# The last experts by token pairs, and an attention that begins with the keys of the first pair

### What does this kernel compute?

```python
x = L0_attn_x                                   # (4, 1024, 128)
x = x + 0.5 * ffn(layernorm(x))
x = x + attention(layernorm(x))
x = x + 0.5 * ffn(layernorm(x))
...
# ffn: h = x @ W_in + b_in; softmax gate, the top 2 of 8 experts;
# mid = relu(h @ W1[e] + b1[e]) (512 wide); sum of route * (mid @ W2[e] + b2[e]); @ W_out + b_out
# attention: 16 heads of 8, scores * rel_emb[clip(|i - j|, 0, 16)], causal mask, softmax, @ V, @ Wo + bo
```

### Which lines change?

Four things are changed together. The second chunk's experts 5, 6 and 7 are done as six units of two token tiles each: experts 5 to 7 for the first pair, then 5 to 7 for the second pair; their f32 buffer is doubled in its width. All twelve projections of the first chunk run beside these six units, and the first pair's normalisation, turn and split beside the last three. The attention's events begin when the first pair's keys are projected and spread; the second pair's normalisation, turn, projections, values and the spreading of its keys are events inside the attention's list, as are the other pairs of the odd keys, spread by GpSimd. The normalisation of the softmax is done by VectorE alone: turn in blocks of 32 by 32, reciprocal, product, turn back. Products with the values are issued two at a time.

```diff
+        SPLIT = 5
+        FFN_UNITS = {1: [(0, e, 0, TPC) for e in range(EXPERTS)] + [(1, e, TPC, TPC) for e in range(SPLIT)]
+                        + [(1, e, t0, TPC // 2) for t0 in (TPC, TPC + TPC // 2) for e in range(SPLIT, EXPERTS)],
+                     2: [(c, e, *CHUNKS[2][c]) for c in range(2) for e in range(EXPERTS)]}
+        NARROW = EXPERTS + SPLIT
+        HALF_DONE = NARROW + EXPERTS - SPLIT
+        LAST_UNIT = len(FFN_UNITS[1]) - 1
...
+            for q, (c, e, _, _) in enumerate(FFN_UNITS[n]):
+                up(q)
...
+                if n == 1 and q >= NARROW:
+                    attn_pe_project(pe, 2 * (q - NARROW))
+                if q:
+                    down(q - 1)
...
+                if n == 1 and q >= NARROW:
+                    attn_pe_project(pe, 2 * (q - NARROW) + 1)
+                if n == 1 and q == LAST_UNIT:
+                    attn_pe_input(pe, 1)
+            down(len(FFN_UNITS[n]) - 1)
...
+                        if q == HALF_DONE + 1:
+
+                            dve.wait_ge(f["added"], HALF_DONE)
+                            small = dve_layer_norm(dve, TPC, TPC // 2, a["xn_ready"])
...
+                attn_dve_project(dve, EVEN)
+                attn_dve_keys(dve, 0, EVENS)
+                add(LAST_UNIT)
...
+        LATE_INPUT = {0: [("L2", 3)], 2: [("L2", 2)], 3: [("L2", 1), ("KA", 4)], 4: [("L2", 0), ("KA", 5)],
+                      5: [("IT", 2), ("ITA", 2)], 6: [("ITD", 2), ("KA", 6)], 7: [("P", 0), ("PA", 0), ("KA", 7)],
+                      8: [("PD", 0), ("KB", 0)], 9: [("P", 1), ("PA", 1), ("KB", 1)], 10: [("PD", 1), ("KB", 2)],
+                      11: [("P", 2), ("PA", 2)], 12: [("PD", 2), ("KB", 3)], 13: [("P", 3), ("PA", 3)],
+                      14: [("PD", 3), ("KB", 4)], 15: [("V2", 2), ("V2A", 2)], 16: [("KB", 5)], 18: [("KB", 6)],
+                      19: [("KB", 7)], 22: [("KB", 8)], 23: [("KB", 9)], 24: [("KB", 10)], 25: [("KB", 11)],
+                      29: [("KB", 12)], 30: [("KB", 13)], 31: [("KB", 14)], 32: [("KB", 15)]}
...
-        PV_LAG = 3
+        PV_LAG, PV_BATCH = 2, 2
...
+                if t % 2 == 0 and n == 0 and u == 0:
+                    if 2 * t < len(STAGES):
+
+                        pe.wait_ge(a["pr_done"], EVEN + g + 1)
+                        pe.wait_ge(a["k_second" if g else "k_first"], 2 * max(g, 1))
+                    else:
+                        pe.wait_ge(a["k_ready"], 4 * g + 4)
...
+        def normalise(dve, i):
+
+            blocks = turned.rearrange("p (c r) -> p c r", r=32)
+            dve.wait_ge(a["cs_ready"], i + 1)
+            yield from gap(dve, dve.transpose(turned, cs[:, i % 2, :]))
+            yield from gap(dve, dve.reciprocal(rec[:], blocks[:, :, HD]))
+            yield from gap(dve, dve.tensor_tensor(blocks[:, :, 0:HD], blocks[:, :, 0:HD],
+                                                  rec[:].unsqueeze(2).to_broadcast([P, 4 * QS, HD]), ALU.mult))
+            if i:
+                dve.wait_ge(a["o_full"], i)
+            dve.transpose(ctxn, turned).then_inc(a["ctxn_ready"], 1)
```

More of the change, by code:

```diff
@@ L361, in build, with units_back, units_of @@
                  2: ((0, 2, "act", "pool"), (2, 4, "dve", "dve"))}
[L363 to L368, removed]
+        SPLIT = 5
[5 more added lines that the diff above has]
+        LAST_UNIT = len(FFN_UNITS[1]) - 1
+        def units_back(n, q):
+            return 1 if n == 1 and q <= NARROW else 2
+        def units_of(n, q, first, last):
+            width = P * FFN_UNITS[n][q][3]
+            start = width * (q % 2) if width < CHUNK else 0
+            return mid32[:, first:last, start:start + width]
         def wait_part(engine, n, kind, q, k):
@@ L428, in bias_sum, with up @@
                 reader[6] = (f["b2_added"], c + 1)
-            def up(c, e):
-                cols, width = tokens_of(n, c), width_of(n, c)
+            def up(q):
+                c, e, t0, tiles = FFN_UNITS[n][q]
+                cols, width = slice(P * t0, P * (t0 + tiles)), P * tiles
                 if n == 1 and c == 0 and e % EPP == 0:
@@ L454, in down @@
                     for ht in range(first, last):
-                        for t in range(CHUNKS[n][c][1]):
+                        for t in range(tiles):
                             o, cols = bank[4 + s][:, P * t:P * (t + 1)], slice(P * t, P * (t + 1))
@@ L540, in ffn_act @@
                 act_fold(act, 0)
-            for c in range(CH):
-                for e in range(EXPERTS):
-                    s, q = e % 2, c * EXPERTS + e
+            for q, (c, e, _, tiles) in enumerate(FFN_UNITS[n]):
+                    s, width = q % 2, P * tiles
                     if n == 1 and c == 0 and e in NEXT_PIECE:
@@ L573, in ffn_act @@
                             act.wait_ge(f["mid32_ready"], q * HT + last)
-                            act.activation(mid_hi[:, s, first:last, 0:width], units_of(n, c, q, first, last),
+                            act.activation(mid_hi[:, s, first:last, 0:width], units_of(n, q, first, last),
                                            ACT.Identity).then_inc(f["hi_act"], 1)
@@ L586, in ffn_act @@
                             attn_act_input(act, 0)
[L587 to L592, removed]
+                        if q >= NARROW:
+                            attn_act_project(act, 2 * (q - NARROW))
+                            attn_act_project(act, 2 * (q - NARROW) + 1)
+                        if q == LAST_UNIT:
+                            attn_act_input(act, 1)
         def dve_ffn_hidden(dve, n, c):
@@ L652, in ffn_dve, with parts @@
         def ffn_dve(dve, n):
-            f, CH = F[n], len(CHUNKS[n])
-            def parts(c, e, between, n_between):
-                s, q = e % 2, c * EXPERTS + e
+            f = F[n]
+            def parts(q, between, n_between):
+                s, width = q % 2, P * FFN_UNITS[n][q][3]
                 if q >= 2:
                     dve.wait_ge(f["dn_full"], q - 1)
-                width = width_of(n, c)
                 for k, (first, last, hi_by, lo_by) in enumerate(PARTS[n]):
                     hi, lo = mid_hi[:, s, first:last, 0:width], mid_lo[:, s, first:last, 0:width]
-                    units = units_of(n, c, q, first, last)
+                    units = units_of(n, q, first, last)
                     if hi_by == "dve":
@@ L763, in ffn_dve @@
                             attn_dve_input(dve, 0)
[L764 to L769, removed]
[L770 to L779 removed]
+                        if NARROW <= q < HALF_DONE + 1:
+                            attn_dve_project(dve, 2 * (q - NARROW))
+                    if q and (n, q) != (2, EXPERTS):
+                        if (n, q) == (2, EXPERTS + 1):
+                            add(EXPERTS - 1)
+                        add(q - 1)
+                        if e == ROUTE_AT[n, c] + 1:
+                            add_bias(c, q)
+                    if n == 1 and q >= NARROW:
+                        if q > HALF_DONE:
+                            attn_dve_project(dve, 2 * (q - NARROW))
+                        attn_dve_project(dve, 2 * (q - NARROW) + 1)
+                        if q == NARROW:
+                            attn_dve_keys(dve, 0, ODD)
+                        if q == LAST_UNIT:
+                            attn_dve_input(dve, 1)
+            if n == 2:
+                add(len(FFN_UNITS[2]) - 1)
+            else:
+                attn_dve_project(dve, EVEN)
+                attn_dve_keys(dve, 0, EVENS)
+                add(LAST_UNIT)
         def ffn_pool(pool, n):
[L783 removed]
+            f = F[n]
             if n == 1:
@@ L788, in ffn_pool @@
                     pool_attention_weights(pool, step)
-                for part in range(2):
-                    attn_pool_keys(pool, KEYS[0], 2 * part, 2 * part + 2)
                 return
[L792 to L800, removed]
+            for q, (_, _, _, tiles) in enumerate(FFN_UNITS[2]):
+                s, (first, last), width = q % 2, PARTS[n][0][0:2], P * tiles
+                wait_part(pool, n, "hi", q, 0)
+                if q >= 2:
+                    pool.wait_ge(f["dn_full"], q - 1)
+                pool.tensor_tensor(mid_lo[:, s, first:last, 0:width], units_of(n, q, first, last),
+                                   mid_hi[:, s, first:last, 0:width], ALU.subtract).then_inc(f["lo_pool"], 1)
         def dve_band(dve):
@@ L885, in attn_dve_input, with input_of, input_columns @@
-        def attn_dve_input(dve, chunk):
-            cols = slice(CHUNK * chunk, CHUNK * (chunk + 1))
-            dve.wait_ge(a["hi_ready"], chunk + 1)
-            dve.tensor_tensor(t_lo[:, cols], bank[ATTN_INPUT_BANK[chunk]], t_hi[:, cols],
+        INPUTS = ((0, TPC), (TPC, TPC // 2), (TPC + TPC // 2, TPC // 2))
+        INPUT_BANK = 7
+        def input_of(i):
+            return {KEY_EVEN: 1, KEY_EVEN_LATE: 2}.get(PROJ[i][0], 0)
+        def input_columns(r):
+            t0, tiles = INPUTS[r]
+            return slice(P * t0, P * (t0 + tiles)), P * tiles
```

(64 more changed lines are left out.)

293 lines of the change are left out of this document (107 added, 186 removed).

### What did one profiled run look like?

One profiled execution on the slowest core, in us unless ns is written; L12 is line 12 of the kernel. 1 busy time (PEld: TensorE's weight loads), 2 busy tenths in 40 slices (PEclk: granted clock), 3 DMA queues, 4 the chain that ended last, 5 costly groups with the idle time before them and its releaser, 6 DMA issues.

```text
span 300.0 us, 7731 instructions; the slowest of 8 cores (296.1 to 300.0 us)
## 1 busy us (share of the span) xinstructions
PE 265.0 (88%) x2985; PEld 191.1 (64%) x3010; DVE 224.2 (75%) x680; ACT 195.2 (65%) x359; POOL 106.3 (35%) x125
## 2 busy tenths in 40 slices
PE   0599999999999999856899989999999999698794
PEld 0376877677668667423666656665666697596794
DVE  4446999888899999979666786779684067668665
ACT  2349998788998988616345435644648687366682
POOL 6333013000050065755998533333233033233341
PEclk9999999999999999969799999999999999799999
DMA  6994000000000000000000000000000000000000
GB/s 142 236 291 156 3 3 2 0 2 3 0 2 3 0 2 3 0 0 1 2 2 1 2 2 3 0 2 3 2 0 2 2 3 0 3 0 2 20 2 17
DMA packets 3219, 6.94 MB, mean 23 GB/s; under 512 B 240, under 2 KB 1904, under 8 KB 3184
## 3 DMA queue, kind: packets, MB, share of 16 engines
q1 hardware_dynamic: 3184, 6.45, 8.0%
HBM read 6.19 MB, written 0.26 MB: 22 GB/s over the span
## 4 chain that ended last, share of the span: by engine, by line
PE 52%; DVE 20%; ACT 10%; POOL 7%; issue 5%; DMA 4%; SPq 1%; ACTq 0%; DVEq 0%; POOLq 0%
PE PS L1194 7%; ACT shared L567 5%; PE PS L443 4%; DVE mid_lo L670 4%; PE PS L458 4%; PE PS L1176 4%; PE PS L444 4%; PE PS L461 4%; PE PS L460 4%; DMA stage_km<-w 4%; PE PS L442 4%; ACT mid_hi L570 3%; PE PS L1179 3%; POOL shared L1279 3%; PE PS L301 3%
## 5 line engine op out<-in xcount | busy, mean ns | idle before, releaser
L567 ACT ACTIVATE shared<-PS,par 128x512 f32<-128x512 f32 (+1 forms) x128 | 72.3, 591 | 13.3 <-PE PS L444 11.8
L1242 ACT ACTIVATE PT<-PS 128x512 f32<-128x512 f32 x80 | 47.6, 598 | 45.8 <-PE PS L1176 22.3
L458 PE MATMUL PS<-weights,mid_hi 128*128 128x128 bf16 x384 | 66.8, 220 | 6.3 <-DVE mid_lo L670 4.7
L460 PE MATMUL PS<-weights,mid_hi 128*128 128x128 bf16 x384 | 66.7, 220 | 0.0
L461 PE MATMUL PS<-weights,mid_lo 128*128 128x128 bf16 x384 | 66.6, 220 | 0.0
L670 DVE TENSOR_TENSOR mid_lo<-shared,mid_hi 128x512 bf16<-128x512 f32 x80 | 58.3, 737 | 6.0 <-ACT mid_hi L570 5.2
L570 ACT ACTIVATE mid_hi<-PS,par 128x512 bf16<-128x512 f32 x64 | 46.1, 720 | 0.0
L458 PEld LDWEIGHTS PS<-weights,mid_hi 128*128 128x128 bf16 x384 | 37.8, 98 | 9.9 <-issue 6.2
L443 PE MATMUL PS<-t_lo,weights 128*128 128x512 bf16 (+1 forms) x128 | 43.0, 336 | 0.9 <-issue 0.3
L444 PE MATMUL PS<-t_hi,weights 128*128 128x512 bf16 (+1 forms) x128 | 42.8, 334 | 0.0
L460 PEld LDWEIGHTS PS<-weights,mid_hi 128*128 128x128 bf16 x384 | 37.8, 98 | 1.8
(11 more groups left out here) (147 smaller groups left out, 471.2 us busy)
## 6 DMA issues: line engine op xcount, KB each, us to landing
stage_km<-w SPq DMA_DIRECT2D x8, 512.0 KB, 13.0
par<-p SPq DMA_DIRECT2D x1, 904.5 KB, 11.6
X<-x SPq DMA_DIRECT2D x2, 256.0 KB, 7.4
c<-k SPq DMA_DIRECT2D x1, 297.0 KB, 4.5
out<-X SPq DMA_DIRECT2D x2, 128.0 KB, 1.8
par<-p SPq DMA_DIRECT2D x1, 236.5 KB, 5.5
```

The source lines that it names most:

```text
L458: pe.matmul(o, m_h, w2_hi[:, e, ht, :], start=(ht == 0 and t == 0), stop=False, skip_group_check=True)
L460: pe.matmul(o, m_h, w2_lo[:, e, ht, :], start=False, stop=False, skip_group_check=True)
L567: act.activation(units_of(n, c, q, ht, ht + 1)[:, 0, :], bank[ht][:, 0:width], ACT.Relu, bias=b1[:, HT * e + ht:HT * e + ht + 1]).then_inc ...
L1242: act.activation(PT[:, i % RING, :, :], bank[4 + i % 2].rearrange("p (j q) -> p j q", j=4), ACT.Exp).then_inc(a["exp_done"], 1)
```

### How long did it take before?

| | before |
|---|---|
| time, median of 3 runs | 301.95 us (301.83 to 301.96) |
| the profiled execution, its own time | 301.84 us |
| span in the trace of its slowest core, core 0 | 300.0 us (cores 296.1 to 300.0) |
| busy TensorE, VectorE, ScalarE, GpSimd | 265.0, 224.2, 195.2, 106.3 us |
| chain that ended last: TensorE, VectorE, ScalarE, GpSimd | 52%, 20%, 10%, 7% of the span |
| mean granted TensorE clock, core 0 | 0.977 |

### What did the forecast say?

The prediction took a chain of dependent steps between first feed-forward and attention, not an engine's throughput, to bind. 301.95 - 5.5 (seam) + 2 (first half) - 2 (softmax sums off TensorE) gave about 296.5 us, range 291 to 301.

### Did it help?

Slower: a run takes 2.6% more time than it did.

The kernel became slower: 309.75 us (median of 4 runs, 309.04 to 310.62) against 301.89 us before. The ratio is 1.0256, with a 95% interval of 1.0230 to 1.0282. In the profiled execution (310.08 us) core 2 was the slowest with 308.0 us; the spans run from 300.2 to 308.0 us and their mean is 303.95 us, where it was 298.05 us before. So the mean grew by 5.9 us (single cores by 0.8 to 10.6 us), and the rest is that the cores now lie further apart.

The account below looks back on a forecast made before the run.

Parts of the forecast that it names:

- 5.5 us gained at the seam: Between first feed-forward and attention: about 6 us of VectorE work moves behind the first score, which comes at 131 to 132 us.
- the six times 4.5 us that were counted: Before the attention: each of the six narrow units, with its VectorE work, was counted on to take 4.5 us.
- 2 us lost in the first half: Attention's first half: it receives the moved 6 us, with VectorE busy 9.94 and GpSimd 11.29 of 12.80 us; 2 us lost.
- 2 us back: Later attention: softmax normalisation leaves a TensorE over nine tenths busy, VectorE gets two turns per block instead; 2 us gained.
- The way to a slower kernel that it named: Narrow units take 5.5 us each, the first score comes no earlier, attention's row maxima come 2 us late: 304 us.

### Why was the prediction wrong?

The main cause: the half of the attention that received the work of the second token pair (the late pair) became 6.3 us longer (29.2 to 35.5 us from the first row maximum to the first reduction over 1024 columns, means of the cores), and the seam before it gave nothing back (39.7 to 39.9 us); the mean core became 5.9 us slower, the slowest 7.9. The prediction priced that half by VectorE's spare time. In the kernel before it went at GpSimd's pace: a stage there, from one of GpSimd's casts of row maxima to the next, took 3.7 us with GpSimd busy 3.46. After the change GpSimd has no more to do in that half (25.6 us on core 0, 26.5 before), but it gets its work later (ahead of that half it had been busy 18.7 us from the first input split on, and now 0), and the engine that ends a stage last changes. The first stage takes 4.88 us on every core, with VectorE busy 4.48 us, because the late pair's normalisation stands in its order ahead of row maxima. The second takes 4.7 us, with TensorE at its lower clock (on core 0 busy 4.92 of 4.92 us). The fourth and fifth take 5.0 and 5.1 us, with GpSimd busy 4.75 and 4.84 us. The seventh takes 4.6 us, with VectorE busy 4.55 us of it, turning the softmax sums.

Three runs each took one piece out again. With the nine Newton operations of the late pair's normalisation left out that half took 32.4 us, with six pieces of the late pair's keys spread over the heads by ScalarE instead of GpSimd 33.4 us, with the softmax sums back on TensorE 34.3 us: 3.1, 2.1 and 1.2 us of the 6.3. The whole kernel ran at 1.0125, 1.0117 and 1.0126 of the kernel before in these three, instead of 1.0256 for the whole change. Against the forecast the seam came out 5.7 us too long (5.5 counted as gained, 0.2 lost), the first half of the attention 4.3 us (2 counted as lost, 6.3 lost) and the second 2.5 us (2 counted as gained, 0.5 lost).

*"5.5 us gained at the seam", because about 6 us of VectorE's work moves behind the first score.* This step failed. The first row maximum came 39.9 us after the first input split, where it had been 39.7 us. The narrow units were not the error: six of them and what lies between took ScalarE 26.7 us (98.34 to 125.05), about the six times 4.5 us that were counted: the first took 7.8 us, as TensorE stands 2.83 us for the input's low part, and the four after it 4.0 us each. Three wide ones took 18.0 us (99.22 to 117.24). The error lies behind the units: from the last Relu to the first score product 10.5 us passed on core 0 (125.05 to 135.57), where the forecast left about 5 to 6. VectorE's busy time from the split to that maximum fell on core 0 only from 37.0 to 34.2 us, and its idle time rose from 2.2 to 5.1 us. Half the tiles do not mean half the normalisation: of its steps, all but the statistics and the last products stay, 0.2 us each. On VectorE all four projections of the first pair's keys stand ahead of the first maximum (three of the wide ones did before), in two pieces of 0.26 us each, and two spreadings of keys of 0.88 us stand on VectorE instead of one of 1.14 us. With the last experts wide again and the rest of the change kept, that maximum came after 38.0 us: half the chain moved away is worth 1.7 us, and the narrow units gave all of it back.

*"2 us lost in the first half."* The term was 6.3 us. The prediction read GpSimd's 11.29 of 12.80 us from the profile and then priced the new work by VectorE. In the kernel before, eleven added reductions, 5.6 us of VectorE on core 0, cost 1.1 us in all: VectorE had room, GpSimd, with 3.46 of 3.70 us a stage, had none. In the changed kernel the late normalisation sits where the stages start, and one of its operations of 0.16 us stands 1.68 us behind GpSimd. So in the first stage VectorE had no room either (without the nine Newton operations that stage took 2.7 instead of 4.88 us, on every core), and GpSimd was busy 2.5 us of each of the first two; the keys that it could have spread meanwhile don't exist yet. They come later, two pieces of 1.15 us in one stage, and make stages of 5.0 and 5.1 us. TensorE, starved at the start, runs at 1.2 GHz for over 9 us on core 0 (granted clock 0.50 from 140.66 to 150.46 us) and stretches its own work there.

*"2 us back", because small products leave a TensorE that is full.* The sign was wrong. With the sums returned to TensorE the changed kernel gained 1.3%, about 3.9 us. VectorE's turns and product, 3.5 us for the first block, stand in order before row maxima that TensorE waits for (2.12 us at the first block, 1.15 and 1.28 us at the third), and the earlier end of the sums draws the next normalisation onto GpSimd's late key pieces (a wait of 3.04 us). Behind the two later places the clock fell to 0.50 for some microseconds; over both parts of the second half it was 0.95, and 1.00 with the sums on TensorE. An engine's high share is no proof that work taken from it returns time, if the work goes to an engine that the first one waits for.

*What the prediction did not see.* Issuing the products with the values in pairs was in the diff, and the prediction didn't price it. Alone on the kernel before it gave 297.52 us against 302.17 us: the largest gain that was measured for a part of the change. It hides in the sum: the second half of the attention stayed at 72 us, 4.3 us won by the pairs and a little more lost again. If the pairs gain as much beside the other parts, these together cost about 12.5 us (7.9 + 4.65); the changed kernel with the sums back on TensorE, whose second half took 68.4 us where pairs alone gave 67.7, speaks for it.

*The way to a slower kernel that it named,* units of 5.5 us and maxima 2 us late, for 304 us, was half right. The units did not do it: six took 26.7 us, not 33, and the first score came 0.8 us earlier on core 0. The row maxima inside the attention were delayed, but by 6 us and not by 2.

Not settled: how the 4.1 us that the softmax sums on VectorE cost the second half divide between the turns (1.4 us lie in its first stage, behind the first block's turns) and the displaced normalisation; and whether the pairs or the shorter distance behind the scores gave the 4.65 us. The three gains in the first half add up to 6.4 us of 6.3, but were not run together. No run added VectorE work to the changed kernel, and none took apart the 10.5 us between the last Relu and the first score.

### What carries over to other kernels?

Before moving work behind a start, find the engine that sets the pace of the stage that receives it, by the time from one of its recurring steps to the next and its busy time within: here 3.46 of 3.70 us on an engine that was 35% busy over the kernel. Then ask the same of each stage with the new work in it, for the pace can pass to another engine. Work that fills a hole may also take away what another engine did in advance in that hole; when the change merely delays the inputs of the pace-setting engine, it pays twice, idle first and overloaded later. And a diff with several parts is priced part by part, also the one-line ones: a batch of two won 4.65 us here, while the parts that the change was named after lost more.

### What did the runs show of the hardware?

- A tiny VectorE operation with two operands in SBUF stood for the rest of a running GpSimd operation: 1.68 us (1.67 to 1.74 on the eight cores) instead of 0.16 us behind an addition of 1.89 us, and 0.54 us beside key pieces of 0.6 us. The eleven added reductions, with one SBUF operand, took 0.68 us each beside the same GpSimd work.
- Halving the width of ScalarE's Relu from 512 to 256 columns brought their starts from 0.57 us to 0.36 us apart, not to half.
- Products on 32 columns of the array, between products on 128, occupied less time in longer runs: 512 of them 20.6 us in runs of two units, 520 of them 27.2 us in runs of one.
- TensorE's granted clock fell to 0.50 (1.2 GHz) at the start of the attention on core 0, behind waits for row maxima of 1.79 and 0.78 us, and stayed there over the first two stages although TensorE was busy all through the second (4.92 of 4.92 us). What it cost hung on the pace: a stage of the kernel before took 3.7 us at 0.50 as at 1.00, since GpSimd filled it.
